# One stacked tile for the two parts of V in a recurrence

## The edit

The tiles for the high and the low part become one tile with two sides. Side h holds the high part of partition half h in its own partitions, and that half's low part in the other 64 partitions. The index j of a unit lies in partition half `j % 4 // 2` of V, so one matmul over 128 partitions sees both parts of its rows; the spread matrix has each row twice, 64 partitions apart. Each of the two evictions, which took all 128 partitions in one instruction, becomes two instructions over 64 partitions each.

```diff
-            vhi = sb("vhi", [P, PLANES, HT], F32R, stack=st)
-            vlo = sb("vlo", [P, PLANES, HT], F32R, stack=st)
+            vst = sb("vst", [P, PLANES, 2, HT], F32R, stack=st)
...
+        def v_stack(hf, rows, side):
+            return tok(vst[64 * rows:64 * rows + 64, CH * hf:CH * hf + CH, side])
...
-                        mm(PS[:, bank, :], R("spread", j), vhi[:, n], start=True, stop=False)
-                        mm(PS[:, bank, :], R("spread", j), vlo[:, n], start=False, stop=False)
+                        mm(PS[:, bank, :], R("spread", j), vst[:, n, j % 4 // 2], start=True, stop=False)
...
-                v.tensor_tensor(tok(half(vlo, hf))[:, :, :, 1:], tok(PS[:, B:B + 2, :])[:, :, :, 0:SEQ - 1],
-                                tok(half(vhi, hf))[:, :, :, 1:].bitcast(F32), ALU.subtract).then_inc(s.vlo_ready, 1)
+                for h in range(2):
+                    last = v.tensor_tensor(v_stack(hf, 1 - h, h)[:, :, :, 1:],
+                                           tok(PS[64 * h:64 * h + 64, B:B + 2, :])[:, :, :, 0:SEQ - 1],
+                                           v_stack(hf, h, h)[:, :, :, 1:].bitcast(F32), ALU.subtract)
+                last.then_inc(s.vlo_ready, 1)
...
-                a(tok(half(vhi, hf))[:, :, :, 1:], tok(PS[:, B:B + 2, :])[:, :, :, 0:SEQ - 1], ACT.Copy)\
-                    .then_inc(s.vhi_ready, 1)
+                for h in range(2):
+                    last = a(v_stack(hf, h, h)[:, :, :, 1:], tok(PS[64 * h:64 * h + 64, B:B + 2, :])[:, :, :, 0:SEQ - 1],
+                             ACT.Copy)
+                last.then_inc(s.vhi_ready, 1)
...
-        put(sel, ROFF, "spread", spread[V_ORDER], j)
+        put(sel, ROFF, "spread", spread[V_ORDER] + np.roll(spread[V_ORDER], P // 2, 0), j)
```

More of the change, by code:

```diff
@@ L1575, in rwkv @@
                     pool.wait_ge(s.mlp_out, HALVES)
-                for t, value in ((wS, 0.0), (kS, 1.0), (vhi, 0.0), (vlo, 0.0)):
-                    last = gp.memset(tok(t[:, :].bitcast(F32))[:, :, :, 0:1], value)
+                for t, value in ((wS[:, :], 0.0), (kS[:, :], 1.0), (vst[:, :].rearrange("p n s t -> p (n s) t"), 0.0)):
+                    last = gp.memset(tok(t.bitcast(F32))[:, :, :, 0:1], value)
                 last.then_inc(s.edges_ready, 1)
```

## What the kernel has to compute

```python
def step(s, rkvw):
    r_t, k_t, v_t, w_t = rkvw
    a = k_t[..., :, None] * v_t[..., None, :]
    out = jnp.einsum('bhi,bhij->bhj', r_t, u * a + s)
    s = a + w_t[..., :, None] * s
    return (s, out)
```

## The kernel as it stood

| what | value |
|---|---|
| time, median of 3 runs | 836.75 us (836.32 to 838.5) |
| span of the profiled execution | 835.1 us |
| TensorE (PE) busy | 736.0 us, 88% |
| VectorE (DVE) busy | 498.4 us, 60% |
| ScalarE (ACT) busy | 342.1 us, 41% |
| GpSimd (POOL) busy | 220.7 us, 26% |
| chain that ended last | PE 73%, DVE 18%, ACT 6% |
| ScalarE eviction of 64x512 (L1470) | 683 ns mean |
| ScalarE eviction of 128x512 (L1449) | 592 ns mean |

### Its profile

The page is one execution under the profiler, slowest core; times in us unless marked ns, Lnnn a source line. Parts: engine busy times, 40 slices in busy tenths (PEclk is TensorE's granted clock), DMA queues, the critical chain, the costliest instruction groups (busy, mean ns, idle before and its releaser), DMA issues.

```text
span 835.1 us, 10006 instructions
## 1 busy us (share of the span) xinstructions
PE 736.0 (88%) x3896; PEld 471.7 (56%) x3896; DVE 498.4 (60%) x801; ACT 342.1 (41%) x575; POOL 220.7 (26%) x241
## 2 busy tenths in 40 slices
PE   5598898789889999999998997989888898899986
PEld 3244456468655565665556753444765676566653
DVE  2526877854785756567434545495876565554662
ACT  2222131133357655556545532304113435665451
POOL 1232854331013121311124414076434100111100
PEclk9899996989989999999999999999787997999999
DMA  9500000000100000000000040000000000000000
GB/s 345 228 1 0 1 0 1 1 2 1 57 1 2 2 2 2 1 2 2 2 1 1 15 150 0 1 0 0 2 0 1 1 1 2 2 2 15 2 15 26
DMA packets 4695, 18.51 MB, mean 22 GB/s; under 512 B 1189, under 2 KB 2727, under 8 KB 3369
## 3 DMA queue, kind: packets, MB, share of 16 engines
q1 hardware_dynamic: 4648, 17.88, 5.7%
HBM read 16.56 MB, written 1.05 MB: 21 GB/s over the span
## 4 chain that ended last, share of the span: by engine, by line
PE 73%; DVE 18%; ACT 6%; issue 3%; DMA 1%; DVEq 0%; SPq 0%; ACTq 0%
PE PS L751 8%; PE PS L577 6%; PE PS L768 6%; PE PS L738 6%; PE PS L432 5%; PE PS L433 5%; PE PS L841 3%; DVE PS L1028 3%; PE PS L703 3%; PE PS L494 2%; PE PS L600 2%; PE PS L692 2%; ACT qst L1470 2%; PE PS L438 2%; DVE mx L1180 2%
## 5 line engine op out<-in xcount | busy, mean ns | idle before, releaser
L1180 DVE TENSOR_REDUCE mx<-PS 128x1 f32<-128x512 f32 (+1 forms) x256 | 133.9, 553 | 67.6 <-PE PS L738 64.3
L1449 ACT ACTIVATE probs<-PS 128x512 f32<-128x512 f32 x192 | 108.4, 592 | 85.7 <-PE PS L751 83.3
L738 PE MATMUL PS<-kst,qst 128*128 128x512 f32 (+1 forms) x256 | 95.3, 393 | 21.4 <-DVE mx L1180 11.7
L751 PE MATMUL PS<-qst,kst 128*128 128x512 f32 x192 | 88.2, 462 | 4.5 <-ACT probs L1449 4.2
L1625 POOL CAST mxs<-mx 128x8 fp32r<-128x8 f32 x32 | 6.2, 193 | 277.6 <-DVE mx L1180 277.6
L738 PEld LDWEIGHTS PS<-kst,qst 128*128 128x128 f32 x256 | 48.7, 196 | 41.2 <-issue 21.1
L751 PEld LDWEIGHTS PS<-qst,kst 128*128 128x128 f32 x192 | 35.9, 187 | 55.5 <-ACT probs L1449 36.5
L1470 ACT ACTIVATE qst<-PS,con 64x512 fp32r<-64x512 f32 x64 | 43.7, 683 | 46.1 <-PE PS L809 45.0
L768 PE MATMUL PS<-probs,vp 128*32 128x256 f32 x768 | 60.5, 391 | 1.1 <-ACT O L1464 1.1
L1558 POOL TENSOR_TENSOR xm<-xm,xaP 128x1024 f32<-128x1024 f32 x20 | 45.3, 2274 | 29.1 <-DVE xm L998 29.1
L1028 DVE TENSOR_TENSOR PS<-PS,kS 128x512 f32<-128x512 f32 x64 | 43.6, 687 | 14.4 <-PE PS L554 14.2
(11 more groups left out here) (204 smaller groups left out, 1551.0 us busy)
## 6 DMA issues: line engine op xcount, KB each, us to landing
wa<-in_wa SPq DMA_DIRECT2D x1, 3328.0 KB, 25.0
wr<-in_w SPq DMA_DIRECT2D x3, 1024.0 KB, 6.0
xm<-in_sel SPq DMA_DIRECT2D x1, 1536.0 KB, 11.6
wr<-in_w SPq DMA_DIRECT2D x1, 1280.0 KB, 14.2
wa<-in_wa SPq DMA_DIRECT2D x1, 1280.0 KB, 7.7
wr<-in_w SPq DMA_DIRECT2D x1, 1152.0 KB, 5.3
con<-in_con SPq DMA_DIRECT2D x1, 1041.0 KB, 8.4
X<-in_x SPq DMA_DIRECT2D x2, 512.0 KB, 5.0
```

The lines of the kernel that those rows point to most:

```text
L738: mm(PS[:, 2 + m % 2, 0:NK], qst[:, G % 3, t, e, qt * P:(qt + 1) * P], kst[:, G % 3, t, 0:NK], start=True, stop=True).then_inc(s.scores_re ...
L751: mm(PS[:, T % 2, :], kst[:, G % 3, t, kt * P:(kt + 1) * P], qst[:, G % 3, t].rearrange("p e q -> p (e q)"), start=True, stop=True)\
L1180: v.tensor_reduce(mx[:, G % 2, qt, col:col + 1], PS[:, 2 + m % 2, 0:NK], AX_X, ALU.max)\
L1449: a(probs[:, G % 2, t, kt], PS[:, T % 2, :], ACT.Exp).then_inc(s.exp_ready, 1)
```

## Expected

VectorE was taken to pace the recurrences where little else is issued, TensorE where projections or the other half's finish are. 7.4 us gained against 5.8 us exposed made about 1.5 us less: 835.3 us, range 831 to 840 us.

## Timing with the edit

The edit cost 1.4% of the run time.

The kernel takes 849.2 us (median of 4 runs, 843.53 to 854.61) where the kernel before, beside it, takes 837.62 us. The ratio is 1.0142, with a 95% interval of 1.0099 to 1.0186. Measured once more in a later set it was 844.28 us (4 runs, 841.0 to 851.4) against 837.32 us, a ratio of 1.0106 (1.0024 to 1.0188). It is slower, by some 7 to 12 us between the medians. A ratio leaves out slow runs (over 1.5% above the fastest of their kernel) and a median counts them, so a ratio need not be the quotient of the medians beside it.

A forecast was written before the change was run, and what follows sets the result against it.

The forecast's parts named there:

- The splits' cost per instruction: At V's two evictions: each split costs its instruction again, 1.01 us on ScalarE and 1.22 us on VectorE.
- The splits' exposed cost: Where a half's recurrence starts: 2.1 us later in a first half, 0.8 us in a second, 5.8 us in all.
- The passes' gain: In the recurrences: 32 passes a layer removed, 3.7 us a layer in the chain of waits, about 7.4 us.
- The counter-case named: Recurrences: passes saved become VectorE waits or lower clock lasts longer, evictions fully exposed; about 840.5 us; slower by over 0.3%: 0.25.

## Review

### Why the prediction was wrong

The prediction was 835.3 us, about 1.5 us faster; the kernel became 12 us slower, and 7 us in the second set. Two terms of its sum failed: the exposed cost of the splits was far too small, and the gain of the passes too large.

**Main cause.** V's high and low parts now need two instructions over 64 partitions each where one over 128 did, each as long as the whole (1.01 us on ScalarE, 1.22 us on VectorE). The bonus matmuls, TensorE's next step, write over V in PSUM, which the subtraction of the low part still reads, so they wait for the last of the four. The low part comes 2.2 us later at a place without slack (5.43 us instead of 3.19 from the start of V's copy to the end of the low part). With the splits alone, every pass kept, the kernel took 1.0156 times the time before (1.0113 to 1.0198), some 13 us more. With the splits taken out of TensorE's way but still there, and a single pass, it took 1.0016 (0.9984 to 1.0047).

**The splits' cost per instruction: right.** The prediction held that half the partitions save nothing and that each eviction costs its duration again. The medians are 1.008 and 1.218 us.

**The splits' exposed cost, forecast as 2.1 us in a first half and 0.8 us in a second, 5.8 us in all: the step that failed.** The wait for the low part itself was near: TensorE stood idle 2.09 us in the first half of each layer and 0.90 us in the second. What came on top of it was left out.

In a second half the prediction asked only when TensorE wants the low part. It overlooked that VectorE's longer subtraction stands ahead of the last scan of the first half's recurrence. That scan started 6.38 us later than before, when VectorE's step for the projections ahead of it (the product with u) had been 4.26 us late. GpSimd and TensorE's sum over the head stand behind that scan, and the second half's start lost 1.3 us instead of 0.8.

And the prediction priced the wait as if the work behind it kept its speed. In the first layer the lower clock came behind the idle 2.09 us, and the bonus matmuls took 3.09 us instead of 1.98. With that wait filled with matmuls that nobody reads, they took 1.98 us at a clock of 1.00, and the delay from V's copy to the first spread matmul was 2.24 us instead of 3.35. The lower clock did not come every time. Three profiled executions have the idle 2.09 us twice each (the changed kernel in both sets, and the splits alone): behind it the bonus matmuls took 2.66 to 3.68 us four times and 1.98 us twice. In the eight places without it (the kernel before, the pass left out alone, the splits out of TensorE's way, the wait filled) they took 1.88 to 1.99 us.

The starts of the four halves lost 8.25 us in the profiled runs, against 5.8 forecast; the times of the splits alone say 13 us.

The Trainium skill, "TensorE: Matmul & The Clock Gate", Part 1, has the lower level as the default and says that activity releases it. The trace agrees in so far as the clock was 0.72 on the mean from 68 to 76 us behind the idle 2.09 us, and 1.00 when the wait was filled. But the kernel before shows 0.79 there without that wait, so the wait isn't all that brings the lower clock.

**The passes' gain, forecast as 7.4 us: too large.** Leaving out the low part's pass alone gave a ratio of 0.9967 (0.994 to 0.9995), 2.8 us, with medians 0.8 us apart. The prediction added up all pieces of the chain of waits that the pass held, 3.7 us a layer, though beside VectorE's scans a shorter TensorE only waits longer. The pages before and after show it for the spread over the high part (before) and the only spread (after), in the groups by line over the whole run (busy us, mean ns, idle before):

```profile
L551 PE MATMUL PS<-vhi,sel 128*128 128x512 f32 x64 | 38.5, 601 | 14.3 <-DVE xc L1043 5.2
```

```profile
L553 PE MATMUL PS<-vst,sel 128*128 128x512 f32 x64 | 40.1, 629 | 20.2 <-DVE sq L1047 7.0
```

TensorE's idle time ahead of the spread that is left grew from 14.3 to 20.2 us (16.7 with the pass left out alone), most of it for VectorE's scans. In the profiled change the recurrences give back 1.7 and 2.3 us a layer. Only the first halves' share of it, 1.18 and 1.31 us, is clear of other causes: with the splits alone, where no pass is saved, the same stretches of the first halves took what they took before to 0.01 us, but those of the second halves came out 0.96 us longer and 3.54 us shorter.

**The counter-case named: half right.** It had passes turning into waits, a lower clock for longer, and evictions exposed in full, and priced them at 840.5 us together. That price does not follow from the prediction's own terms: added to the 836.75 us that it started from, 5.8 us exposed and nothing gained make 842.6 us. The evictions were exposed, part of the passes' time turned into waits, and the lower clock did come, but a pass less on TensorE is not what cost the time: with the pass taken away alone, the mean clock of the profiled run fell from 0.949 to 0.931 and the kernel was still faster. That fits a lower clock that costs where TensorE is awaited and nothing where it waits for VectorE; no run shows this by itself.

**The parts together.** The splits alone (1.0156) and the pass left out alone (0.9967) add up to +1.23%, between the two results of the whole change, +1.42% and +1.06%.

**What stays open.** In the profiled runs 7.6 of the 12.5 us arise where the program is the same, most of it in the attention and at the end (a clock of 0.81 over the last 22 us, where it was 1.00). The end at least is not the splits' doing. From 626.6 us of the span before to the last output the change lost 2.89 us. The five other profiles (the changed kernel once more, either part alone, the splits out of TensorE's way, the wait filled) lost 2.9 to 6.3 us there too, the one with only the pass left out 6.3 us, and its whole run was no slower than before. Runs of the kernel before alone differ by as much: 830.7 us at a mean clock of 0.958 in one, 841.8 us at 0.942 in another. How much of the rest follows from the change, and how much is the one run that was profiled, these runs don't tell apart; nor do the times with the wait filled (843.55 us, against 844.28 beside it and 849.2 earlier) settle how much of the loss the clock carries in all.

### What to carry to other kernels

Before an instruction is cut into two over half the partitions, count it as two whole ones, and look at what waits for the last of them; the timeline's start times show the slack, and here it was 0.05 us. A saved matmul is worth what it holds where TensorE is the one waited for. There a wait put ahead of dense matmuls can cost more than its length, because they may run behind it at the lower clock, as they did in four places of six here. If a split can't be avoided, let the next engine wait only for what it truly needs: here a read from a copy and a narrower wait recovered nearly the whole loss (1.0016 instead of 1.0142 and 1.0106).

### What had not been expected of the hardware

Runs of the kernel before spread by 11 us, with 830.7 us at a mean clock of 0.958 in one and 841.8 us at 0.942 in another, as much as the change costs. Taking 64 of 3,896 matmuls away lowered the mean granted clock of the profiled run from 0.949 to 0.931 and yet left the kernel faster, by 0.8 us between the medians and 2.8 us by the ratio. So between two kernels the mean clock over a run says little on its own; the clock of the stretch in which TensorE is awaited (0.72 instead of 0.79 at the first handover) says more.
